# Attention over paged keys: a key page, the new values and two copies change their engine

## The chip, the cores and the metric

The kernel runs on one NeuronCore of a Trainium2 chip. The metric is the device time of one launch in microseconds (us), as the median of several runs. Engines go by these names: TensorE (PE, with its weight loads as PEld), VectorE (DVE), ScalarE (ACT), GpSimd (POOL) and SyncE (SP). A lower case q behind a name (SPq) is that engine's instruction queue.

## The reference, cut to what matters

The network has four layers; the change touches the attention of the last one. There are 32 sequences of 32 new tokens each, 32 query heads and 8 key heads of width 128. Each sequence reads 16 cached pages of 32 tokens through a block table, adds its own new keys and values, and masks the cached part by its length.

```python
q = _rope(_rmsnorm(q, q_norm_w), pos)
k = _rope(_rmsnorm(k, k_norm_w), pos)
kc = k_cache[block_table].reshape(bsz, L, HK, D)       # L = 16 pages x 32 tokens
vc = v_cache[block_table].reshape(bsz, L, HK, D)
k_all = jnp.concatenate([kc, k], axis=1)
v_all = jnp.concatenate([vc, v], axis=1)
...
scores = jnp.einsum('bqhd,bkhd->bhqk', q, k_all) * SCALE
scores = jnp.where(valid[:, None, None, :], scores, -1e+30)
probs = jax.nn.softmax(scores, axis=-1)
o = jnp.einsum('bhqk,bkhd->bqhd', probs, v_all)
return jnp.einsum('bse,de->bsd', o.reshape(bsz, seqlen, HQ * D), Wo)
```

## The kernel before

The kernel is one launch of several phases with a barrier between them. Attention is done in two passes, hh = 0 and 1, of four key heads each. A pass is project_phase (queries, keys and values of all tokens, with the pages of sequence 0 loaded at its end), attend_phase (the loop of this study) and output_phase.

attend_phase goes over 32 sequences b; each has four units m, one per key head. Buffers alternate by s = b % 2. Each engine runs its own program, and semaphores order them. A loop iteration covers two sequences (eight units), with the first iteration written out ahead of the loop ("peeled").

- SyncE (block.sync): read_pages (L1470 on) loads 13 page numbers of the block table into registers with one instruction; the three other pages of a sequence (PG = 3) are gathered by GpSimd. load_pages (L1481) then issues one DMA per page into kq[s], after a wait for qk_done, which counts units whose scores are done. new_values (L1537) loads the new value rows of the sequence before into vn, after a wait for fresh_done (L1638 of two sequences before).
- GpSimd: copies of the indices (L1565, L1566), three gathers of key pages (L1573), a wait for pv_done, four gathers of value rows (L1578).
- TensorE, per unit u: scores of u (L1600, L1602; the first of a sequence wait for all 16 pages and the queries), transposes of the probabilities of u - 2 (L1612), products with the cached values of u - 3 (L1630). In unit 1 the new tokens' probabilities of the sequence before are transposed too (L1619), and in unit 2 they are multiplied with its new values (L1638).
- VectorE, per unit: row minimum of the scores plus mask (L1735), reciprocal of the row sum (L1748), scaling of the probabilities of the unit before (L1752, L1753: fresh and pm). In unit 0 the mask of the sequence comes first (L1729); at the end of unit 1 keep_fresh builds fT (L1760).
- ScalarE, per unit: keep copies the transposed probabilities of two units before out of PSUM (L1676, pT), then the exponential (L1700). In unit 1 fetch copies the queries and new keys of the next sequence from qkT into kq (L1682); in unit 3 out copies the output of the sequence before from PSUM to qkT (L1687).

The semaphore k_in[s] counts the pages that SyncE loaded, kq_ready the fetch copies and o_kept the out copies. One unit of the pass is so set by the order on TensorE:

```python
for m in range(NU):
    scores(i, m, first)
    turn((m - 2) % NU, u - 2)
    ...
    values(i if m >= 3 else i - 1, (m - 3) % NU, u - 3)
```

Of the kernel before, what the change touches and what calls it, by code (L numbers as in the profile page):

```python
# [18 lines left out]
NB, NS, D = 32, 32, 512  # L19
# [18 lines left out]
PAGES, PS, NPP = 64, 32, 16  # L38
# [3 lines left out]
HH = HK // 2  # L42
# [1211 lines left out]
def project_phase(k, hh):  # L1254
# [31 lines left out]
    with nc.Block() as block:  # L1286
        @block.sync
        def _(sp):
            for c in range(KC):
                sp.dma_start(wraw[:, c, :], wsrc[hh, 2, :, c, :]).then_inc(wraw_in[c], 16)  # L1290
            sp.dma_start(tab[:].rearrange("p j t d -> p (j t d)"), dram["ropetab"]).then_inc(tab_in, 16)
            for t in range(TILES):
                sp.wait_ge(v_kept, t + 1)
                for b in range(BPT):
                    sp.dma_start(vdst[t * BPT + b], vs[b * NS:(b + 1) * NS, t % 2, :].rearrange("p (h d) -> p h d", h=HH))\
                        .then_inc(v_out[t % 2], 16)
            for j in range(3, GROUPS):
                for c in range(KC):
                    sp.wait_ge(wlow, (j - 3) * KC + c + 1)
                    sp.dma_start(wraw[:, c, :], wsrc[hh, j, :, c, :]).then_inc(wraw_in[c], 16)  # L1300
            pages = read_pages(k, 0)
            sp.wait_ge(wlow, (GROUPS - 2) * KC)
            load_pages(k, sp, hh, pages, k.kq0, k.k_in0)
            for o in v_out:
                sp.wait_ge(o, 16 * BPT * TILES // 2)
# [161 lines left out]
    k.end_phase(ctx)  # L1467


def read_pages(k, b):  # L1470


    return k.nc.values_load_multi_w_load_instructions(
        k.table[0:1, bass.ds(b * NPP + PG, NPP - PG)], engines=[mybir.EngineType.SP], min_val=0, max_val=PAGES - 1,
        skip_runtime_bounds_check_because="the table is clamped to the pages on the chip")[1]


# [7 lines left out]
def attend_phase(k, hh):  # L1485
# [46 lines left out]
    with nc.Block() as block:  # L1532
        @block.sync
        def _(sp):
            def new_values(b, s):

                sp.dma_start(vn[:, s, :], vnew[bass.ds(b * HH * NS, HH * NS), :]).then_inc(vn_in[s], 16)  # L1537

            def body(i, first):
                for s in range(2):  # L1540
                    b = i * 2 + s
                    if not (first and s == 0):
                        pages = read_pages(k, b)
                        if not first:
                            sp.wait_ge(qk_done, (b - 1) * HH)
                        load_pages(k, sp, hh, pages, kq[s], k_in[s])
                        if not first:
                            sp.wait_ge(fresh_done, b - 1)
                        new_values(b - 1, 1 - s)
            peeled(sp, NB // 2, body)  # L1550
            sp.wait_ge(fresh_done, NB - 2)
            new_values(NB - 1, 1)
            sp.wait_ge(qk_done, (NB - 1) * HH)
            sp.dma_start(wo_raw, dram["wo"][hh, 0:2].rearrange("h p n -> p h n")).then_inc(wo_in, 16)

# [113 lines left out]
        @block.scalar  # L1669
        def _(act):  # L1670
            def keep(m, u):
                us = m % 2
                act.wait_ge(t_done, u + 1)
                if not isinstance(u, int) or u >= 2:
                    act.wait_ge(pv_done, u - 1)
                act.copy(pT[:, us, :], tps[:, 0, :]).then_inc(pT_kept, 1)  # L1676

            def fetch(b, s):

                if not isinstance(b, int) or b >= 2:  # L1680
                    act.wait_ge(qk_done, (b - 1) * HH)
                act.copy(kq[s][:, NPP * HH:, :], k.qkT[:, bass.ds(b, 1)].rearrange("p o h n -> p (o h) n")).then_inc(kq_ready, 1)  # L1682

            def out(b, s):

                act.wait_ge(fresh_done, b + 1)
                act.copy(k.qkT[:, bass.ds(b, 1), HH:, :].rearrange("p o g n -> p (o g n)"), ops[:, s, :]).then_inc(o_kept, 1)  # L1687
            fetch(0, 0)

            def body(i, first, last):  # L1690
                for m in range(NU):
                    us, u = m % 2, i * NU + m
                    s, j = m // HH, i if m >= HH else i - 1
                    if not (first and m < 2):
                        keep((m - 2) % NU, u - 2)
                        act.wait_ge(rv_ready, u - 1)
                    act.wait_ge(low_done, u + 1)
                    if not (first and m < 4):
                        act.wait_ge(t_done, u - 3)
                    act.activation(pm[:, m % 4, :], sm[:, us, 0:KL], ACT.Exp, bias=low[:, us:us + 1], scale=-1.0,  # L1700
                                   accum_out=rs[:, us:us + 1]).then_inc(exp_done, 1)
                    if m % HH == 1 and not (last and s == 1):
                        fetch(i * 2 + s + 1, 1 - s)
                    if m % HH == 3 and not (first and m < HH):
                        out(j * 2 + 1 - s, 1 - s)
            body(0, True, False)
            with act.Fori(1, NB // 2 - 1) as i:
                body(i, False, False)
            body(NB // 2 - 1, False, True)
            keep(NU - 2, NB * HH - 2)  # L1710
            keep(NU - 1, NB * HH - 1)
            out(NB - 1, 1)

        @block.vector
        def _(dve):
            dve.memset(mask[:, CL:KL], 0.0)
            dve.memset(mask[:, KL:], -NEG).then_inc(mask_ready, 1)
            dve.wait_ge(mask_ready, 1)
            dve.wait_ge(blank_done, 1)

            def body(i, first):
                for m in range(NU):
                    s, h, us = m // HH, m % HH, m % 2
                    u, b = i * NU + m, i * 2 + s
                    if h == 0:

                        if not (first and s == 0):
                            dve.wait_ge(low_done, b * HH)
                        dve.tensor_scalar(mask[:, 0:CL], k.c("iota512"), k.klen[:, bass.ds(b, 1)], -NEG,  # L1729
                                          ALU.is_ge, ALU.mult).then_inc(mask_ready, 1)  # L1730
                        dve.wait_ge(mask_ready, b + 2)
                    dve.wait_ge(qk_done, u + 1)
                    if not (first and m < 2):
                        lone_wait(dve, exp_done, u - 1, passed)
                    dve.tensor_tensor_reduce(out=sm[:, us, :].rearrange("p (j n) -> p j n", j=2), in0=sps[:, us, :, 0:CA],  # L1735
                                             in1=mask[:].rearrange("p (j n) -> p j n", j=2), scale=1.0, scalar=3e38,
                                             op0=ALU.add, op1=ALU.min, accum_out=low[:, us:us + 1]).then_inc(low_done, 1)
                    if not (first and m < 1):
                        scale((m - 1) % NU, u - 1, (i if m >= 1 else i - 1) * 2 + ((m - 1) % NU) // HH)
                    j = i if m >= HH else i - 1  # L1740
                    if m % HH == 1 and not (first and m < HH):
                        keep_fresh(j * 2 + 1 - m // HH)

            def scale(m, u, u_batch):

                us = m % 2
                dve.wait_ge(exp_done, u + 1)
                dve.reciprocal(rv[:, us:us + 1], rs[:, us:us + 1]).then_inc(rv_ready, 1)  # L1748
                if m % HH == 0 and (not isinstance(u, int) or u >= 2 * HH):
                    dve.wait_ge(fT_done, u_batch - 1)  # L1750
                dve.wait_ge(rv_ready, u + 1)
                dve.tensor_scalar(fresh[:, m // HH, m % HH, :], pm[:, m % 4, CL:KL], rv[:, us:us + 1], None, ALU.mult)  # L1752
                dve.tensor_scalar(pm[:, m % 4, 0:CL], pm[:, m % 4, 0:CL], rv[:, us:us + 1], None, ALU.mult).then_inc(p_ready, 1)  # L1753

            def keep_fresh(b):

                dve.wait_ge(fT_done, b + 1)
                if not isinstance(b, int) or b > 0:
                    dve.wait_ge(fresh_done, b)
                dve.tensor_tensor(fT[:], bc(tps[:, 1, 0:P], 1, HH), bc(k.c("block4"), 2, P), ALU.mult).then_inc(fT_kept, 1)  # L1760
            peeled(dve, NB // 2, body)
            scale(NU - 1, NB * HH - 1, NB - 1)
            keep_fresh(NB - 1)
    k.end_phase(ctx, True)


# [467 lines left out]
```

## Time and profile before

| what | value |
|---|---|
| median of 3 runs | 1553.81 us (1552.55 to 1560.66) |
| profiled execution, its own time | 1554.41 us |
| its span, first to last instruction | 1552.2 us |
| mean granted TensorE clock | 0.984 |
| PE busy | 1438.6 us (93%) |
| DVE busy | 924.0 us (60%) |
| ACT busy | 710.6 us (46%) |
| POOL busy | 739.5 us (48%) |

The busy times are those of the whole span. The two attention loops lie at about 395 to 740 us and 993 to 1340 us of it. Register loads, semaphores and DMA issues aren't counted as busy, so SyncE has no row here; what it does is read from the order of time of its queue.

### The profile page before, as it was taken

The page shows a single profiled execution, that of the slowest core. Times are in us where ns is not written, and L with a number is a line of the kernel's source. Part 1 is how long each engine was busy: PE and PEld are TensorE (multiplying, and loading weights), DVE is VectorE, ACT ScalarE, POOL GpSimd, SP SyncE. Part 2 cuts the span into 40 slices and gives each one's busy share as a digit, 9 for nine tenths or more (in the row PEclk, how much of TensorE's full clock was granted, in tenths as well). Part 3 has the DMA queues.
Part 4 walks back from the last instruction along what each step waited for, and adds up shares of the span by engine and source line. Part 5 has one row for each costly group of instructions (what it writes and reads, how often), then busy time and mean ns, then how long its engine had stood idle before and what let it go on. Part 6 is the DMA issues. An engine that isn't in the chain of part 4 may idle for free. (4 is left out here: it accounts for less than half of the span.)

```text
span 1552.2 us, 30158 instructions
## 1 busy us (share of the span) xinstructions
PE 1438.6 (93%) x8091; PEld 1186.1 (76%) x8091; DVE 924.0 (60%) x2415; ACT 710.6 (46%) x1924; POOL 739.5 (48%) x860
## 2 busy tenths in 40 slices
PE   2889789999899999999999999899999999899998
PEld 2868447888678888888787888678888888787777
DVE  8634651776566766676442677566666666445443
ACT  1011123666566666666211666556666666322211
POOL 6141241666666667675400566667667676100300
PEclk9989899999999999999999999999999999999999
DMA  5700325100567777776313110277777777311101
GB/s 177 276 33 1 116 67 153 43 28 27 156 194 209 212 202 213 207 209 171 95 47 122 55 48 24 81 201 209 207 202 211 208 212 209 119 47 54 65 27 41
DMA packets 190839, 201.00 MB, mean 129 GB/s; under 512 B 26531, under 2 KB 150467, under 8 KB 189636
## 3 DMA queue, kind: packets, MB, share of 16 engines
q1 hardware_dynamic: 163332, 118.44, 25.5%
q0 software_dynamic: 27456, 81.95, 18.8%
q8 instruction: 24, 0.39, 0.1%
q14 instruction: 27, 0.22, 0.0%
HBM read 189.72 MB, written 10.57 MB: 129 GB/s over the span
## 5 line engine op out<-in xcount | busy, mean ns | idle before, releaser
L1735 DVE CUSTOM_DVE_ANT_0 smin<-sps,mask 128x576 f32<-128x576 f32 x256 | 193.9, 758 | 207.4 <-PE sps L1602 205.6
L1578 POOL DMA_INDIRECT vb<-in_vrows,vidx x256 | 247.4, 966 | 120.9 <-issue 84.1
L1630 PE MATMUL ops<-pT,vb 128*128 128x128 f32 x2048 | 271.3, 276 | 2.0 <-DMA vb<-in_vrows,vidx 2.0
L1454 POOL TENSOR_TENSOR qc<-qc,qs 128x256 f32<-128x256 f32 x160 | 158.6, 1010 | 224.5 <-DVE qs L1434 224.3
L1676 ACT COPY pT<-tps 128x512 f32<-128x512 f32 x256 | 149.8, 585 | 252.0 <-PE tps L1612 249.0
L1630 PEld LDWEIGHTS ops<-pT,vb 128*128 128x128 f32 x2048 | 249.5, 192 | 2.5 <-DMA vb<-in_vrows,vidx 2.5
L1573 POOL DMA_INDIRECT kq<-in_kpages,kidx x186 | 180.4, 970 | 87.9 <-POOL vidx L1566 50.1
L1700 ACT ACTIVATE pm<-smin,low 128x544 f32<-128x544 f32 x256 | 191.8, 749 | 5.0 <-DVE low L1735 4.5
L1600 PE MATMUL sps<-kq 128*128 128x288 f32 x512 | 171.4, 416 | 23.6 <-DMA kq<-in_kpages 20.3
L1316 PE MATMUL pq<-wh,x3h 128*128 128x512 f32 x384 | 158.8, 413 | 4.1 <-PEq L153 4.1
L1612 PE MATMUL tps<-cst,pm 128*128 128x128 f32 x1024 | 154.6, 274 | 3.7 <-DVE pm L1753 3.7
L1602 PE MATMUL sps<-kq 128*128 128x256 f32 x512 | 152.6, 380 | 0.0
L1316 PE MATMUL pq<-wh,x3l 128*128 128x512 f32 x384 | 152.3, 397 | 0.0
L1316 PE MATMUL pq<-wl,x3h 128*128 128x512 f32 x384 | 152.0, 396 | 0.0
L1612 PEld LDWEIGHTS tps<-cst,pm 128*128 128x128 f32 x1024 | 127.2, 141 | 31.5 <-DVE pm L1753 6.6
L1753 DVE TENSOR_SCALAR pm<-pm,rv 128x512 f32<-128x512 f32 x256 | 133.3, 521 | 0.0
L1600 PEld LDWEIGHTS sps<-kq 128*128 128x128 f32 x512 | 82.6, 191 | 62.1 <-issue 56.0
L1386 ACT ACTIVATE kq<-pq 128x128 f32<-128x128 f32 x320 | 84.0, 277 | 86.1 <-PE pq L1316 86.1
L1602 PEld LDWEIGHTS sps<-kq 128*128 128x128 f32 x512 | 97.3, 190 | 26.8
L1875 PE MATMUL acc<-woh,ohi 128*128 128x512 f32 x256 | 101.2, 395 | 7.7 <-DVE olo L1845 7.7
L1875 PE MATMUL acc<-woh,olo 128*128 128x512 f32 x256 | 100.8, 394 | 0.0
L1875 PE MATMUL acc<-wol,ohi 128*128 128x512 f32 x256 | 100.6, 393 | 0.0
(348 smaller groups left out, 2487.9 us busy)
## 6 DMA issues: line engine op xcount, KB each, us to landing
kq<-in_kpages SPq DMA_DIRECT2D x832, 64.0 KB
kq<-in_wqkv SPq DMA_DIRECT2D x48, 256.0 KB, 2.7
toep<-scratch_kpad SPq DMA_DIRECT2D x16, 512.0 KB, 5.2
worw<-in_wo SPq DMA_DIRECT2D x28, 256.0 KB, 2.7
rtab<-scratch_ropetab SPq DMA_DIRECT2D x2, 2048.0 KB, 10.3
scratch_vnew<-qc SPq DMA_DIRECT2D x64, 64.0 KB, 1.8
vb<-in_vrows,vidx POOLq DMA_INDIRECT x256
vn<-scratch_vnew SPq DMA_DIRECT2D x64, 64.0 KB
```

Of the source, the lines that this page charges most:

```text
L1316: last = pe.matmul(pq[:, t % 4, :], x[:, c, t * P:(t + 1) * P], w[:, slot, c, :], start=(i == 0), stop=(i == 3 * KC - 1))
L1454: half = pool.tensor_tensor(cos_part[:, :, o], cos_part[:, :, o], sin_part[:, :, 1 - o], ALU.add)
L1573: pool.indirect_dma_start(kb[s][:, j].rearrange("p h t -> p (h t)"), None, krows, bass.IndirectOffsetOnAxis(kidx[:, s, j:j + 1], 0)).then_ ...
L1578: pool.indirect_dma_start(vb[:, s, c, :], None, vrows, bass.IndirectOffsetOnAxis(vidx[:, s, c:c + 1], 0)).then_inc(v_in[s], 16)
L1600: pe.matmul(sps[:, us, 0, 0:CA].rearrange("p (j t) -> p j t", t=PS), q, kb[s][:, 0:CUT, h, :], start=True, stop=True)
L1602: pe.matmul(sps[:, us, 1, 0:CB].rearrange("p (j t) -> p j t", t=PS), q, kb[s][:, CUT:, h, :], start=True, stop=True).then_inc(qk_done, 1)
L1612: last = pe.transpose(tps[:, 0, c * P:(c + 1) * P], pm[:, us, c * P:(c + 1) * P], k.c("ident"))
L1630: last = pe.matmul(ops[:, s, h * P:(h + 1) * P], vb[:, s, c, h * HD:(h + 1) * HD], pT[:, us, c * P:(c + 1) * P], start=(h == 0 and c == 0) ...
L1676: act.copy(pT[:, us, :], tps[:, 0, :]).then_inc(pT_kept, 1)
L1700: act.activation(pm[:, m % 4, :], sm[:, us, 0:KL], ACT.Exp, bias=low[:, us:us + 1], scale=-1.0, accum_out=rs[:, us:us + 1]).then_inc(exp_d ...
L1735: dve.tensor_tensor_reduce(out=sm[:, us, :].rearrange("p (j n) -> p j n", j=2), in0=sps[:, us, :, 0:CA], in1=mask[:].rearrange("p (j n) -> ...
L1875: last = pe.matmul(acc[:, t, :], o[:, s, cols], w[:, s, :], start=(first and j == 0), stop=(last_head and j == 2))
```

## The change

In attend_phase SyncE reads 12 page numbers instead of 13 and loads 12 pages. ScalarE reads the sixteenth page number itself (value_load) and issues the DMA of that page, in unit 0 after the exponential, for the next sequence. ScalarE also issues the new values, in unit 1 after the exponential, for the sequence in work. The copies fetch and out go from ScalarE to VectorE: fetch stands in unit 2 ahead of the row minimum, out at the end of unit 3; the first fetch stands behind VectorE's masks and its wait for blank_done. VectorE's loop now has its last iteration written out too. The page list that SyncE loads for sequence 0 in project_phase stays complete.

```diff
-            pages = read_pages(k, 0)
+            pages = read_pages(k, 0, NPP)
...
-def read_pages(k, b):
+def read_pages(k, b, end):
...
-        k.table[0:1, bass.ds(b * NPP + PG, NPP - PG)], engines=[mybir.EngineType.SP], min_val=0, max_val=PAGES - 1,
+        k.table[0:1, bass.ds(b * NPP + PG, end - PG)], engines=[mybir.EngineType.SP], min_val=0, max_val=PAGES - 1,
...
         @block.sync
         def _(sp):
-            def new_values(b, s):
-
-                sp.dma_start(vn[:, s, :], vnew[bass.ds(b * HH * NS, HH * NS), :]).then_inc(vn_in[s], 16)
-
             def body(i, first):
                 for s in range(2):
                     b = i * 2 + s
                     if not (first and s == 0):
-                        pages = read_pages(k, b)
+                        pages = read_pages(k, b, NPP - 1)
                         if not first:
                             sp.wait_ge(qk_done, (b - 1) * HH)
                         load_pages(k, sp, hh, pages, kq[s], k_in[s])
-                        if not first:
-                            sp.wait_ge(fresh_done, b - 1)
-                        new_values(b - 1, 1 - s)
             peeled(sp, NB // 2, body)
-            sp.wait_ge(fresh_done, NB - 2)
-            new_values(NB - 1, 1)
...
-            def fetch(b, s):
-
-                if not isinstance(b, int) or b >= 2:
-                    act.wait_ge(qk_done, (b - 1) * HH)
-                act.copy(kq[s][:, NPP * HH:, :], k.qkT[:, bass.ds(b, 1)].rearrange("p o h n -> p (o h) n")).then_inc(kq_ready, 1)
-
-            def out(b, s):
-
-                act.wait_ge(fresh_done, b + 1)
-                act.copy(k.qkT[:, bass.ds(b, 1), HH:, :].rearrange("p o g n -> p (o g n)"), ops[:, s, :]).then_inc(o_kept, 1)
-            fetch(0, 0)
+            def last_page(b, s):
+
+                page = act.value_load(k.table[0:1, bass.ds(b * NPP + NPP - 1, 1)], min_val=0, max_val=PAGES - 1)
+                act.dma_start(kb[s][:, NPP - 1], kpages[bass.ds(page, 1)].rearrange("o p (h t) -> (o p) h t", h=HH)).then_inc(k_in[s], 16)
+
+            def new_values(b, s, first):
+
+                if not first:
+                    act.wait_ge(fresh_done, b - 1)
+                act.dma_start(vn[:, s, :], vnew[bass.ds(b * HH * NS, HH * NS), :]).then_inc(vn_in[s], 16)
...
-                    if m % HH == 1 and not (last and s == 1):
-                        fetch(i * 2 + s + 1, 1 - s)
-                    if m % HH == 3 and not (first and m < HH):
-                        out(j * 2 + 1 - s, 1 - s)
+                    if m % HH == 0 and not (last and s == 1):
+                        last_page(b + 1, 1 - s)
+                    if m % HH == 1:
+                        new_values(b, s, first)
...
         @block.vector
...
+            def fetch(b, s):
+
+                if not isinstance(b, int) or b >= 2:
+                    dve.wait_ge(qk_done, (b - 1) * HH)
+                dve.tensor_copy(kq[s][:, NPP * HH:, :], k.qkT[:, bass.ds(b, 1)].rearrange("p o h n -> p (o h) n"))\
+                    .then_inc(kq_ready, 1)
+            fetch(0, 0)
...
+                    if h == 2 and not (last and s == 1):
+                        fetch(b + 1, 1 - s)
...
+                    if m % HH == 3 and not (first and m < HH):
+                        out(j * 2 + 1 - m // HH, 1 - m // HH)
...
+            def out(b, s):
+
+                dve.wait_ge(fresh_done, b + 1)
+                dve.tensor_copy(k.qkT[:, bass.ds(b, 1), HH:, :].rearrange("p o g n -> p (o g n)"), ops[:, s, :]).then_inc(o_kept, 1)
```

## Rows read from the trace of the kernel before

**Rows 1.** Busy us of each engine in a stretch of the first pass, with DMA share.

```profile
core 0: us, PE busy (x) PEld busy (x) DVE busy (x) ACT busy (x) POOL busy (x), PEclk, DMA share, GB/s
430.00:720.00 290.00, 281.64 (x1860) 241.98 (x1861) 196.07 (x612) 184.32 (x390) 199.59 (x250) 1.00 0.74 208
```

**Rows 2.** Order of time on PE: L1638, first and thirtieth of each pass.

```profile
416.63 1.02 PE L1638 MATMUL ops<-fT,vn 128*128 128x512 f32 x2
...
719.45 1.02 PE L1638 MATMUL ops<-fT,vn 128*128 128x512 f32 x2
...
1011.57 1.02 PE L1638 MATMUL ops<-fT,vn 128*128 128x512 f32 x2
...
1315.80 1.02 PE L1638 MATMUL ops<-fT,vn 128*128 128x512 f32 x2
```

**Rows 3.** The same, one sequence: start us, us, instruction, [idle before <-releaser].

```profile
637.24 1.02 PE L1638 MATMUL ops<-fT,vn 128*128 128x512 f32 x2
...
640.35 0.65 PE L1600 MATMUL sps<-kq 128*128 128x288 f32 x2
...
643.52 0.60 PE L1612 MATMUL tps<-cst,pm 128*128 128x128 f32 x4
...
645.88 0.60 PE L1612 MATMUL tps<-cst,pm 128*128 128x128 f32 x4
...
647.21 1.02 PE L1638 MATMUL ops<-fT,vn 128*128 128x512 f32 x2
...
650.72 0.75 PE L1600 MATMUL sps<-kq 128*128 128x288 f32 x2 [0.24 <-issue]
```

**Rows 4.** Order of time on SyncE's queue.

```profile
642.12 6.54 SPq L1481 DMA_DIRECT2D kq<-in_kpages  x13
648.86 0.33 SPq L1537 DMA_DIRECT2D vn<-scratch_vnew  x1
652.28 6.54 SPq L1481 DMA_DIRECT2D kq<-in_kpages  x13
...
662.68 6.55 SPq L1481 DMA_DIRECT2D kq<-in_kpages  x13
```

**Rows 5.** Waits of SyncE's queue, 400 to 720 us: total us, times, longest.

```profile
SPq L1537 <- PE ops L1638: 5.0, 7, 2.2
```

**Rows 6.** Line 1473, load of page numbers: ns min/median/max, first and last start.

```profile
L1473 SPq TENSOR_LOAD <-table x64: 2664/2673/2887, 327.3 to 1307.6; - x64
```

**Rows 7.** Order of time on DVE in the sequence of rows 3.

```profile
640.83 0.48 DVE L1729 TENSOR_SCALAR mask<-cst,klen 128x512 f32<-128x512 f32 x1
641.65 0.76 DVE L1735 CUSTOM_DVE_ANT_0 smin<-sps,mask 128x576 f32<-128x576 f32 x1 [0.33 <-PE sps L1602]
...
642.68 0.59 DVE L1753 TENSOR_SCALAR pm<-pm,rv 128x512 f32<-128x512 f32 x1
...
645.40 0.68 DVE L1760 TENSOR_TENSOR fT<-tps,cst 128x512 f32<-128x512 f32 x1
```

**Rows 8.** Order of time on ACT in that sequence, unit 0 and the next.

```profile
642.45 0.75 ACT L1700 ACTIVATE pm<-smin,low 128x544 f32<-128x544 f32 x1
...
644.15 0.58 ACT L1676 COPY pT<-tps 128x512 f32<-128x512 f32 x1 [0.86 <-PE tps L1612]
```

**Rows 9.** Order of time on POOL, from one value gather to the next sequence's.

```profile
648.18 0.95 POOL L1578 DMA_INDIRECT vb<-in_vrows,vidx  x1 [0.45 <-issue]
...
656.63 0.95 POOL L1573 DMA_INDIRECT kq<-in_kpages,kidx  x1 [0.30 <-issue]
658.65 0.95 POOL L1578 DMA_INDIRECT vb<-in_vrows,vidx  x1 [1.06 <-PE ops L1630]
```

**Rows 10.** Groups of DVE by form: a copy from PSUM in the output phase.

```profile
L1862 DVE COPY y<-acc 128x512 f32<-128x512 f32 x8 | 5.5, 692 | 2.5 <-PE acc L1875 2.5
```

**Rows 11.** Order of time near the end of the first pass, DVE and POOL.

```profile
727.59 1.35 DVE L1752 TENSOR_SCALAR fresh<-pm,rv 128x32 f32<-128x32 f32 x1
727.63 1.27 POOL L1585 TENSOR_TENSOR wol<-kq,woh 128x512 fp32r<-128x512 f32 x1
```

**Rows 12.** Order of time on PE: first scores of the first pass's second sequence.

```profile
408.06 0.72 PE L1600 MATMUL sps<-kq 128*128 128x288 f32 x2 [2.13 <-DMA kq<-in_kpages]
```

More of the change, by code:

```diff
@@ L1692, in body @@
                     us, u = m % 2, i * NU + m
-                    s, j = m // HH, i if m >= HH else i - 1
+                    s, b = m // HH, i * 2 + m // HH
                     if not (first and m < 2):
@@ L1711, in _ @@
             keep(NU - 1, NB * HH - 1)
-            out(NB - 1, 1)
         @block.vector
@@ L1719, in _, with body @@
             dve.wait_ge(blank_done, 1)
-            def body(i, first):
+            def fetch(b, s):
[4 more added lines that the diff above has]
+            fetch(0, 0)
+            def body(i, first, last):
                 for m in range(NU):
@@ L1760, in keep_fresh @@
                 dve.tensor_tensor(fT[:], bc(tps[:, 1, 0:P], 1, HH), bc(k.c("block4"), 2, P), ALU.mult).then_inc(fT_kept, 1)
-            peeled(dve, NB // 2, body)
+            def out(b, s):
+                dve.wait_ge(fresh_done, b + 1)
+                dve.tensor_copy(k.qkT[:, bass.ds(b, 1), HH:, :].rearrange("p o g n -> p (o g n)"), ops[:, s, :]).then_inc(o_kept, 1)
+            body(0, True, False)
+            with dve.Fori(1, NB // 2 - 1) as i:
+                body(i, False, False)
+            body(NB // 2 - 1, False, True)
             scale(NU - 1, NB * HH - 1, NB - 1)
             keep_fresh(NB - 1)
+            out(NB - 1, 1)
     k.end_phase(ctx, True)
```

## Prediction

> **What bounds the kernel now.** I read four views in this order: the busy time of each engine by stretch, the start times of one matmul that runs once per sequence, the order of time on TensorE and SyncE, and the waits of SyncE's own queue. In the attention loop TensorE counts 281.6 busy us in 290 [rows 1], which looks like an engine at its bound. But the ends of matmuls are modelled and overlap, so the period has to come from starts. The matmul of the new values, L1638, runs once per sequence. From the first to the thirtieth of its starts in the first pass lie 302.82 us, 10.44 per sequence, and in the second pass 304.23, 10.49 [rows 2]. One sequence in which nothing held TensorE up took 647.21 - 637.24 = 9.97 [rows 3]. So about half a microsecond of each sequence is waiting. It stands in front of the first scores of a sequence: from 640.35 to 650.72 are 10.37 instead of 9.97, and the 0.40 too many lie before the scores at 650.72 [rows 3], which need all 16 key pages.
>
> SyncE issues 13 of those pages one by one. It takes 6.54 us for them (0.50 each), issues the new values 0.20 later for 0.33, and starts the next pages at 652.28 and 662.68: cycles of 10.16 and 10.40, 10.28 in the mean [rows 4]. The gap of some 3 us before each batch is mostly one load of 13 registers from the page table, 2.67 us [rows 6]. Is this cycle held up by someone? In 320 us the queue waited for an engine seven times, 5.0 us, all before the new values [rows 5]; over some 30 sequences that is 0.17 each. 10.28 + 0.17 = 10.45 against a measured 10.44: SyncE's queue, issuing without pause, sets the period. Its only waits are for TensorE's L1638, so a late TensorE makes the next pages late too.
>
> **SyncE after the change.** It loses per sequence one page (0.50), the new values with the gap before them (0.53) and one register of 13 (2.67 / 13 = 0.21): 10.28 - 1.24 = 9.04. The wait for fresh_done goes with the new values. At 9.04 against TensorE's 9.97 it runs ahead until it stands at its wait for qk_done. From there twelve pages take 6.04; the last of 13 landed within 2.06 of the end of its issue (648.66 to 650.72) [rows 3, 4], so the pages are there 8.1 after the wait ends and have at least 9.97. That leaves 1.9 us for a late landing, and the stall goes to TensorE's own 9.97, if none of the four parts below is later.
>
> **VectorE.** It gets two copies. The output copy reads PSUM, 128x512: the same form took 0.69 elsewhere [rows 10]. The query copy, 128x640 between SBUF tiles, isn't in the trace on this engine: from below the pm scaling's 0.48 for 512 columns, as the mask shows it, from above 0.69 x 640/512 = 0.86; nearest in kind is the mask, 0.48 x 640/512 = 0.60, which I take [rows 7, 10]. The query copy comes in unit 2 ahead of the row minimum L1735. It starts when fT ends, 645.40 + 0.68 = 646.08, and ends at 646.68; minimum and scaling of the unit before take 1.62 from there (641.65 to 643.27 in unit 0), so 648.30 [rows 7]. TensorE asks for that only after the 1.02 of new values from 647.21 and the next scores, past 648.9 [rows 3]: hidden, with 0.6 to spare; without this cover it costs up to 0.60. The output copy at the end of unit 3 is followed at once by the mask of the next sequence. The mask moves from 640.83 to 641.52 and ends at 642.00, so the minimum starts 0.35 later than 641.65, the pm scaling ends at 643.62 instead of 643.27, and TensorE's transposes at 643.52 wait 0.10 [rows 3, 7]. Bounds: 0 where pm takes 0.48 rather than the 0.59 of this row, 0.25 if the copy costs 0.15 more. I take 0.10.
>
> **ScalarE.** Two copies leave it. I credit nothing: it waits for transposes anyhow, as the keep at 644.15 after an exponential that ended at 643.20 shows [rows 8]. It gets two DMA issues and a load of one register. In unit 1 the new values' issue (0.50 at SyncE's pace) takes the place of the query copy; its wait for fresh_done is for the sequence two before, long done. Behind it are queued the next keep and exponential. In unit 0 the last page goes between the exponential and the keep. Its price c is 0.50 plus the register: from below 0.21, from above the whole 2.67 of the 13-register load if that cost is fixed; one register is nearest to a thirteenth, so c = 0.71 [rows 4, 6]. The exponential, 0.35 later, ends at 643.55; the keep of 0.58 must be done by the transposes of 645.88, so it may begin at 645.30 and c may be 1.75 [rows 3, 8]. Hidden at 0.71. By the Trainium skill (DMA: Bandwidth & Descriptors, Latency and other measured facts) a tensor_load has a floor of about 600 ns; by that c would be 1.10 and the sum the same.
>
> **GpSimd.** Nothing is moved on its queue, but its own cycle is close: from 648.18 its gathers run to 656.63 + 0.95 = 657.58, 9.40, and the next could follow after the usual 0.30: 9.70. It waited 1.06 for TensorE there [rows 9]. Against 9.97 it has 0.27 left. I charge 0.02 to the forecast for gathers that come late.
>
> **Start.** The first query copy moves behind VectorE's wait for the blank matmuls, which delays the first scores by about one copy, 0.60; TensorE waits 2.13 for pages before the second sequence [rows 12], so it is hidden. The shorter page list gives some 0.4 per pass there and at the end.
>
> **Sum.** 9.97 + 0.10 + 0.02 = 10.09. 29 x 10.09 = 292.6: 10.2 us less in the first pass, 11.6 in the second, 0.8 at the ends, 22.6 together. The profiled execution took 1554.4 (its span is 1552.2); its time is within 0.6 of the median of the runs. Forecast: 1532.
>
> **Rivals.** A, GpSimd becomes the bound. VectorE and GpSimd shut each other out: an operation of VectorE on only 32 columns took 1.35 while GpSimd's 1.27 subtraction ran [rows 11]. If the query copy stops a gather for all of its 0.60, GpSimd's cycle is 10.30 and the time 1554.4 - (302.8 - 298.7) - (304.2 - 298.7) - 0.8 = 1544; at 0.86 it is 10.56 and 1559. Against it: VectorE runs the mask and four pm scalings per sequence already, and the gathers beside them take their 0.95 [rows 7, 9]. The Trainium skill (SBUF — State Buffer, Who interferes with whom) says this more sharply: a copy in a 2-port mode takes the port pair that GpSimd shares, and the second to issue blocks fully; the section on its bandwidth-pool intuition gives a DMA from GpSimd that went from about 620 to 3100 ns beside such a copy. By that a gather would be 2.5 longer, the cycle 12.2 and the time 1654. The 1.35 agrees with the exclusion; no gather of rows 9 shows the size.
>
> B, the gain isn't there, since the DMA engines and not the issue set the landing: 1554. The DMA share is 0.74 [rows 1], and the twelve pages now run beside the value gathers. Against it stands that SyncE's own cycle equals the period. The Trainium skill (DMA: Bandwidth & Descriptors, Issuing engines are not separate DMA queues) speaks for B: issuing from several engines only saves the sequencer's time, usually small relative to the transfer. In rows 4 that time is the whole cycle, so here it would be what is saved.
>
> C, slower: ScalarE stands in the register load. With 2.67 c is 3.17, the keep ends at 643.55 + 3.17 + 0.58 = 647.30 and TensorE's transposes of 645.88 stall 1.42, in 62 sequences 88 us: 1620. It decides at c = 1.75, and from c = 2.23, a register load of 1.73, the kernel is over 0.5% slower (30 us over the forecast, 62 x 0.48). For it: the only load in the trace takes 2.67; against it: that one fetches 13.
>
> **How the numbers follow.** Forecast with its own range of 1523 (no stall at all: 29 x 9.97 saves 13.7 and 15.1, and some 2 at the ends) to 1541: 0.66. VectorE's chain 0.15 longer per unit 0 than I have it, 1541 to 1546: 0.06. A, 1544 to 1559: 0.13, half of it faster. B: 0.07. C: 0.08. Half a per cent, 7.8 us, is about what a measurement of this kernel can tell from no change. Faster 0.66 + 0.06 + 0.06 = 0.78, same 0.14, slower 0.08. The range 1522 to 1547 leaves out B, C and half of A, 0.21.
>
> **What would show it.** Right: L1638 in steps of 10.0 to 10.2; SyncE standing at qk_done with a cycle of its own near 9; no wait for pages before the first scores; the mask about 0.7 later behind the output copy. A shows as gathers or index copies of GpSimd over 1.3 and first scores that wait for its gathers; B as first scores that still wait for pages issued early; C as a long register load in ScalarE's queue and transposes that wait for a late keep. I'm wrong if the period stays over 10.3.

## The result and the profile after

| kernel | median of 20 runs | range |
|---|---|---|
| before | 1554.99 us | 1547.86 to 1562.49 |
| changed | 1551.47 us | 1547.49 to 1555.47 |

The ratio is 0.9965 with a 95% interval of 0.9952 to 0.9979: a gain of 0.35%, where 1.4% was forecast. The time lies outside the range of the prediction. The profiled execution of the changed kernel took 1551.55 us, with a span of 1549.4 us.

First the starts of the new values' matmul, now L1629, in the order of time on TensorE; they answer to [rows 2].

```profile
414.23 1.02 PE L1629 MATMUL ops<-fT,vn 128*128 128x512 f32 x2
...
717.99 1.02 PE L1629 MATMUL ops<-fT,vn 128*128 128x512 f32 x2
...
1010.83 1.02 PE L1629 MATMUL ops<-fT,vn 128*128 128x512 f32 x2
...
1312.37 1.02 PE L1629 MATMUL ops<-fT,vn 128*128 128x512 f32 x2
```

Over 29 sequences these are 303.76 us in the first pass, 10.47 each, and 301.54 in the second, 10.40 each. Before it was 10.44 and 10.49. The loop has its old period, but is something else holding it now? Next come the waits in a stretch of the first pass, 430 to 715 us: the total in us, how many, the longest. The first row is of SyncE's own queue.

```profile
SPq L1481 <- PE sps L1593: 39.7, 27, 1.6
```

```profile
PEld tps L1603 <- DVE pm L1754: 18.3, 27, 1.0
PEld sps L1591 <- issue: 13.3, 55, 0.4
...
DVE smin L1734 <- DVE mask L1728: 10.8, 27, 0.5
...
PE tps L1603 <- DVE pm L1754: 7.4, 26, 0.6
```

SyncE stands once per sequence, 1.5 us in the mean, at its wait for the scores: it is ahead, where before it waited seven times and only because TensorE was late [rows 5]. No row names a page as what TensorE waited for. In its place stands a wait that the kernel before hardly had: once per sequence TensorE's transposes wait for VectorE's scaling (pm), and once per sequence VectorE's row minimum (smin) waits for its own mask. The order of time shows where. One sequence on TensorE (start us, us, instruction, [idle before <- releaser]), to be read beside [rows 3]:

```profile
644.92 1.02 PE L1629 MATMUL ops<-fT,vn 128*128 128x512 f32 x2
...
648.03 0.65 PE L1591 MATMUL sps<-kq 128*128 128x288 f32 x2
...
651.75 0.66 PE L1603 MATMUL tps<-cst,pm 128*128 128x128 f32 x4 [0.38 <-DVE pm L1754]
...
655.49 1.02 PE L1629 MATMUL ops<-fT,vn 128*128 128x512 f32 x2
...
658.60 0.65 PE L1591 MATMUL sps<-kq 128*128 128x288 f32 x2
```

And VectorE in the same sequence and at the next change of sequence, to be read beside [rows 7]:

```profile
648.12 0.48 DVE L1754 TENSOR_SCALAR pm<-pm,rv 128x512 f32<-128x512 f32 x1
648.51 0.68 DVE L1766 COPY qkT<-ops 128x512 f32 x1
649.11 0.56 DVE L1728 TENSOR_SCALAR mask<-cst,klen 128x512 f32<-128x512 f32 x1
650.18 0.76 DVE L1734 CUSTOM_DVE_ANT_0 smin<-sps,mask 128x576 f32<-128x576 f32 x1 [0.51 <-DVE mask L1728]
...
651.21 0.48 DVE L1754 TENSOR_SCALAR pm<-pm,rv 128x512 f32<-128x512 f32 x1
...
659.68 0.55 DVE L1728 TENSOR_SCALAR mask<-cst,klen 128x512 f32<-128x512 f32 x1
660.54 0.76 DVE L1734 CUSTOM_DVE_ANT_0 smin<-sps,mask 128x576 f32<-128x576 f32 x1 [0.30 <-DVE mask L1728]
```

The chain is pm, output copy, mask, a gap, row minimum, pm. In the kernel before, an unhindered sequence had its scores at 640.35 and the minimum at 641.65, 1.30 later [rows 3, 7]. Now the minimum comes 2.15 after the scores (648.03 to 650.18) and 1.94 in the next sequence (658.60 to 660.54): late by 0.85 and 0.64. The scaling before had 0.25 in hand before TensorE asked for it (643.27 to 643.52) [rows 3, 7], so TensorE stalls 0.60 and 0.39. Added to 9.97 this is 10.57 and 10.36, the two periods that alternate in this pass: 644.92 to 655.49 is 10.57. In the second pass they are mostly 10.44 and 10.36.

### The profile page after: what moved, and what is told of

It is laid out like the page before. It is cut to its first block and busy times, and to the rows that moved or that the text cites. A ratio compares the mean times of both kernels' runs of the same rounds, so it can differ in the third digit from the quotient of the medians.

```text
span 1549.4 us, 30305 instructions
## 1 busy us (share of the span) xinstructions
PE 1443.8 (93%) x8091; PEld 1181.8 (76%) x8091; DVE 989.9 (64%) x2543; ACT 641.0 (41%) x1797; POOL 733.9 (47%) x860
## 3 DMA queue, kind: packets, MB, share of 16 engines
HBM read 189.72 MB, written 10.57 MB: 129 GB/s over the span
## 5 line engine op out<-in xcount | busy, mean ns | idle before, releaser
L1591 PE MATMUL sps<-kq 128*128 128x288 f32 x512 | 167.9, 410 | 6.3 <-issue 2.5
L1603 PEld LDWEIGHTS tps<-cst,pm 128*128 128x128 f32 x1024 | 122.8, 141 | 60.8 <-DVE pm L1754 41.6
L1754 DVE TENSOR_SCALAR pm<-pm,rv 128x512 f32<-128x512 f32 x256 | 126.1, 492 | 0.0
L1855 DVE TENSOR_TENSOR olo<-qkT,ohi 128x1024 fp32r<-128x1024 f32 x32 | 40.6, 1274 | 98.2 <-ACT ohi L1842 98.2
```

Source lines behind the costliest of these rows:

```text
L1591: pe.matmul(sps[:, us, 0, 0:CA].rearrange("p (j t) -> p j t", t=PS), q, kb[s][:, 0:CUT, h, :], start=True, stop=True)
L1603: last = pe.transpose(tps[:, 0, c * P:(c + 1) * P], pm[:, us, c * P:(c + 1) * P], k.c("ident"))
```

## The experiments

All have the kernel before as their comparison on the same chip: 1553.08 us for the first four, 1552.91 for the others. The first theory is that VectorE's chain at the change of sequence sets the period now. The rivals are the query copy, also moved to VectorE, and transfers or gathers that would hold the period whatever VectorE does.

**out_back: the output copy alone returns to ScalarE** (the added call is in ScalarE's program, the removed one in VectorE's).

```diff
                     if m % HH == 1:
                         new_values(b, s, first)
+                    if m % HH == 3 and not (first and m < HH):
+                        out(b - 1, 1 - s)
...
-                    if m % HH == 3 and not (first and m < HH):
-                        out(j * 2 + 1 - m // HH, 1 - m // HH)
```

> The changed kernel, with only the output copy back on ScalarE, in unit 3 after the exponential. First theory (VectorE's chain at the change of sequence: scaling, output copy, mask, row minimum, which makes TensorE's transposes of unit 3 wait 0.39 to 0.60 us per sequence): the copy's 0.60 us leaves the chain, L1629 comes every 9.97 to 10.05 us instead of 10.36 to 10.57, and the time is 1524 to 1531 us. Rival, the query copy in unit 2 is what makes VectorE late: the time stays at 1551 us. Rival, transfers or GpSimd's gathers hold the period above 10.3 whatever VectorE does: 1545 us or more, with TensorE waiting for pages or gathers instead.

Measured: 1528.15 us, ratio 0.9843 (0.9807 to 0.9879). VectorE's order of time at a change of sequence:

```profile
655.60 0.48 DVE L1736 TENSOR_SCALAR mask<-cst,klen 128x512 f32<-128x512 f32 x1
656.41 0.76 DVE L1742 CUSTOM_DVE_ANT_0 smin<-sps,mask 128x576 f32<-128x576 f32 x1 [0.34 <-PE sps L1593]
```

The row names TensorE again as what the minimum waited for, and in this pass 29 sequences took 291.48 us (420.31 to 711.79), 10.05 each. By the ratios (0.9965 and 0.9843 of the same kernel before) one copy of 0.68 us per sequence is worth 1.2%, some 19 us. The rivals' 1551 and 1545 are out.

**fetch_back: the query copy alone returns to ScalarE** (added and removed as above).

```diff
                     if m % HH == 1:
                         new_values(b, s, first)
+                    if m % HH == 1 and not (last and s == 1):
+                        fetch(b + 1, 1 - s)
...
-                    if h == 2 and not (last and s == 1):
-                        fetch(b + 1, 1 - s)
```

> The changed kernel, with only the query copy back on ScalarE, in unit 1 after the new values. First theory (VectorE's chain at the change of sequence): the copy lay beside TensorE's work in unit 2, so nothing changes, 1549 to 1553 us, and TensorE's wait at the transposes of unit 3 stays. Rival, the query copy is what makes VectorE late: 1524 to 1531 us. Rival, transfers: 1551 us.

Measured: 1549.74 us, ratio 0.9983 (0.9965 to 1.0001), and the wait of the transposes stays (430 to 710 us):

```profile
PEld tps L1603 <- DVE pm L1754: 16.0, 26, 0.7
```

The query copy on VectorE costs next to nothing, as forecast.

**mask_first: both copies on VectorE, the next sequence's mask ahead of the output copy.** The function blank holds the mask of L1728 with its wait for low_done, and unit 0 keeps only the wait for mask_ready.

```diff
                     if m % HH == 1 and not (first and m < HH):
                         keep_fresh(j * 2 + 1 - m // HH)
+                    if m % HH == 3 and not (last and s == 1):
+                        blank(b + 1)
                     if m % HH == 3 and not (first and m < HH):
                         out(j * 2 + 1 - m // HH, 1 - m // HH)
```

> The changed kernel, with VectorE's mask of the next sequence issued ahead of the output copy at the end of unit 3, instead of behind it at the start of unit 0; both copies stay on VectorE. First theory, with the queue's work between the end of the mask and the row minimum (0.30 to 0.51 us) as its largest part: that work runs beside the output copy, the minimum starts right behind the copy, some 0.4 us earlier, and the period falls to 10.0 to 10.1 us, the time to 1526 to 1534 us. If the 1.1 us of the two operations themselves were the whole matter and the queue's work nothing, their order makes no difference: 1549 to 1553 us. Rival, transfers or gathers: 1545 us or more.

Measured: 1528.72 us, ratio 0.9858 (0.9823 to 0.9894). VectorE's order of time:

```profile
650.43 0.48 DVE L1722 TENSOR_SCALAR mask<-cst,klen 128x512 f32<-128x512 f32 x1
650.82 0.69 DVE L1772 COPY qkT<-ops 128x512 f32 x1
651.42 0.75 DVE L1738 CUSTOM_DVE_ANT_0 smin<-sps,mask 128x576 f32<-128x576 f32 x1
```

The same operations in another order give the missing gain. From the start of the first of the two to the minimum it is 0.99 us here and 1.67 in the changed kernel (648.51 to 650.18). Between the end of the mask and the minimum there are again 0.51, but now the copy runs beneath them. So the two operations alone aren't too long for the slack: what makes TensorE wait is the copy together with a gap that nothing covers. Taking away the one (out_back) or covering the other is enough.

**queues_only: the issues move, both copies stay on ScalarE** (the edits of out_back and fetch_back together).

> The change without its copies: the page and the new values are issued from ScalarE, both copies stay on ScalarE as before. First theory: SyncE no longer sets the period, VectorE's chain is that of the kernel before, so L1629 comes every 9.97 to 10.05 us, 1523 to 1530 us, unless ScalarE's load in unit 1 (new values and query copy) makes a keep late. Rival, transfers or gathers hold the period above 10.3: 1545 us or more.

Measured: 1526.15 us, ratio 0.9834 (0.9798 to 0.9869), the lowest median of the study; values_only, out_back and mask_first lie within its interval. 29 sequences of the second pass take 290.02:

```profile
998.93 1.02 PE L1629 MATMUL ops<-fT,vn 128*128 128x512 f32 x2
...
1288.95 1.02 PE L1629 MATMUL ops<-fT,vn 128*128 128x512 f32 x2
```

That is 10.00 each; 28 of the 29 take 9.96 or 9.97, the period at which nothing holds TensorE up [rows 3]. So SyncE's issue was the bound, and moving two of its 14 issues frees nearly the whole stall.

**copies_only: the copies move, SyncE issues all as before.**

```diff
-                        pages = read_pages(k, b, NPP - 1)
+                        pages = read_pages(k, b, NPP)
...
                         load_pages(k, sp, hh, pages, kq[s], k_in[s])
+                        if not first:
+                            sp.wait_ge(fresh_done, b - 1)
+                        new_values(b - 1, 1 - s)
...
-                    if m % HH == 0 and not (last and s == 1):
-                        last_page(b + 1, 1 - s)
-                    if m % HH == 1:
-                        new_values(b, s, first)
```

> The other half of the change: both copies on VectorE as changed, while SyncE issues all 13 pages and the new values again. First theory (VectorE's chain at the change of sequence costs 0.39 to 0.60 us, SyncE's cycle is 10.28): both limits hold at once, L1629's matmul comes every 10.4 to 10.6 us, with waits of the first scores for pages and of the transposes for VectorE in turn, 1551 to 1561 us. Rival, the two stalls add up since each makes the other's engine late: 10.28 + 0.45, 10.7 us, about 1567 us. Rival, the moved issues never gave anything and the copies alone made the changed kernel's small gain: 1549 to 1552 us, without waits for pages.

Measured: 1554.86 us, ratio 1.0006 (0.9991 to 1.0022). The period is 10.48 in the first pass (415.01 to 719.03) and TensorE's waits are those of the changed kernel (430 to 710 us):

```profile
PEld tps L1612 <- DVE pm L1748: 16.5, 26, 0.8
```

The time came as the theory had it, one part did not: the waits did not alternate. With VectorE at 10.36 to 10.57 a SyncE of 10.28 is no longer seen: TensorE waits for no page in this stretch, and in the loop of the second pass for three, 0.31 to 1.67 us. The two limits neither add up nor take turns; the longer one holds. That the copies alone made the changed kernel's small gain is out too: here there is none, 1.0006 against 0.9965, and the moved issues by themselves give queues_only's 0.9834.

**dve_unrolled: the changed kernel with VectorE's loop written out.**

```diff
-            with dve.Fori(1, NB // 2 - 1) as i:
+            for i in range(1, NB // 2 - 1):
                 body(i, False, False)
```

> The changed kernel with VectorE's loop written out in full, so that its waits and addresses are constants; the same operations in the same order. Theory: the 0.30 to 0.51 us between the end of the mask and the row minimum is queue work (register arithmetic and waits against registers) that no operation covers; the gap becomes the 0.22 us that the written-out last iteration shows, the period about 10.28, and the time about 9 us less than the changed kernel's, 1540 to 1545 us. Rival, the gap is the time in which the mask's own semaphore comes back and has nothing to do with registers: 0.30 and more stays, 1549 to 1553 us.

Measured: 1543.19 us, ratio 0.9931 (0.9907 to 0.9954). VectorE's order of time:

```profile
648.70 0.48 DVE L1728 TENSOR_SCALAR mask<-cst,klen 128x512 f32<-128x512 f32 x1
649.39 0.76 DVE L1734 CUSTOM_DVE_ANT_0 smin<-sps,mask 128x576 f32<-128x576 f32 x1 [0.21 <-DVE mask L1728]
```

The gap is 0.21 where it was 0.30 and 0.51, and the period 10.31 (417.81 to 716.79). The waits between the mask and the minimum are against registers in the loop and against constants here. In the changed kernel one register operation for the wait for the scores (L1731) stands right behind the mask's end in each sequence; in the first it is (ns: min, median, max)

```profile
L1731 DVEq FUSED_REGOPS  x1: 53/53/53, 649.7 to 649.7; - x1
```

and in the next an ALU_OP of 40 ns at 660.3. Here there is none. These 0.04 to 0.05 us are only a part of the 0.09 and 0.30 by which the gap shrinks; the rest, and the 0.21 that stay, are not taken apart. That writing the loop out shortens the gap is shown, and the rival that 0.30 and more stays is out; how much of it is register work isn't shown. The mask is shorter too, 0.48 for 0.56. Together it is worth 8 us by the medians and, over the 29 sequences of both passes, 8.4 us in the traces (4.78 and 3.58); the ratios, whose intervals just touch, give 0.34% or some 5 us.

**values_only and page_only: one of the two issues moves, the copies stay on ScalarE.** The first, against queues_only:

```diff
-                        pages = read_pages(k, b, NPP - 1)
+                        pages = read_pages(k, b, NPP)
...
-                    if m % HH == 0 and not (last and s == 1):
-                        last_page(b + 1, 1 - s)
```

> Of the change only the new values go to ScalarE's queue; SyncE issues all 13 pages, both copies stay on ScalarE. Theory: SyncE's cycle loses 0.53 us and its wait for fresh_done, 10.28 to 9.75, just under TensorE's 9.97; the period falls to 9.97 to 10.05 with a few late pages, 1525 to 1533 us. Rival, the page is needed as well, since at 9.75 a late landing is never made up: 10.1 to 10.3, 1534 to 1546 us.

The second, against queues_only as well:

```diff
                         load_pages(k, sp, hh, pages, kq[s], k_in[s])
+                        if not first:
+                            sp.wait_ge(fresh_done, b - 1)
+                        new_values(b - 1, 1 - s)
...
-                    if m % HH == 1:
-                        new_values(b, s, first)
```

> Of the change only the sixteenth page goes to ScalarE's queue; the new values stay on SyncE with their wait, both copies stay on ScalarE. Theory: SyncE's cycle loses 0.71 us, 10.28 to 9.57, but the wait for fresh_done before the new values still ties it to TensorE: its pages then start about 1 us after a sequence does and land near 9.4 of 9.97, so the period falls to 9.97 to 10.1 with more late pages than when both move, 1526 to 1536 us. Rival, the tie through fresh_done was most of the loss: 1540 us or more.

Measured: values_only 1528.00 us, ratio 0.9837 (0.9815 to 0.9859); page_only 1533.14, 0.9877 (0.9853 to 0.9901). Either brings SyncE under TensorE. With the new values left on SyncE its queue waits once per sequence (430 to 710 us):

```profile
SPq L1537 <- PE ops L1638: 14.7, 28, 1.3
```

That pages are late more often then was expected, and is hardly shown: the profiled execution was the fastest of the four, 1527.80, and after the first two sequences TensorE waits in it once for a page of SyncE's. Its periods are 10.08 in the mean of the first pass (412.20 to 704.65). Some of its periods are up to 0.4 longer without a row that says why, and what makes the other three executions slower was not traced.

```profile
426.51 0.75 PE L1600 MATMUL sps<-kq 128*128 128x288 f32 x2 [0.63 <-DMA kq<-in_kpages]
```

## Why the prediction was wrong

**Right: the bound.** SyncE's queue set the period, and after the change it runs ahead with 27 waits for the scores. Taking their 1.47 in the mean from the period of 10.47 leaves 9.00 for its own cycle, where 9.04 was forecast. queues_only shows the predicted value of this step by itself: 9.97 plus one disturbance per pass.

**Right: the query copy.** It takes 0.65 in the mean, where 0.60 was taken, and is hidden in unit 2: the row minimum behind it still waits for TensorE.

```profile
653.70 0.66 DVE L1714 COPY kq<-qkT 128x640 f32 x1
654.55 0.76 DVE L1734 CUSTOM_DVE_ANT_0 smin<-sps,mask 128x576 f32<-128x576 f32 x1 [0.19 <-PE sps L1593]
```

The interval of fetch_back (0.9965 to 1.0001) overlaps that of the changed kernel (0.9952 to 0.9979).

**Right: ScalarE.** The load of one register, bounded by 0.21 and 2.67, took 0.28. The rows are those of L1671 (ns: min, median, max) and the order of time of ScalarE's engine and queue:

```profile
L1671 ACTq TENSOR_LOAD <-table x62: 273/278/471, 399.4 to 1308.0; - x62
```

```profile
650.98 0.75 ACT L1690 ACTIVATE pm<-smin,low 128x544 f32<-128x544 f32 x1 [0.73 <-DVE low L1734]
...
651.76 0.35 ACTq L1672 DMA_DIRECT2D kq<-in_kpages  x1
652.51 0.59 ACT L1667 COPY pT<-tps 128x512 f32<-128x512 f32 x1 [0.69 <-PE tps L1603]
```

Load and issue are done 0.40 before the keep, which waits for TensorE. The floor of 600 ns that the Trainium skill gives (DMA: Bandwidth & Descriptors, Latency and other measured facts) is twice what this load took; the measurement decides. Rival C is out.

**Right: GpSimd.** It waits for TensorE before the value gathers as before [rows 9], and the gathers beside the two new copies take 0.96 and 0.97 in the mean (430 to 715 us):

```profile
L1569 POOL DMA_INDIRECT vb<-in_vrows,vidx x109 | 105.4, 967 | 53.9 <-issue 27.5 <-PE ops L1621 26.5
L1564 POOL DMA_INDIRECT kq<-in_kpages,kidx x82 | 78.8, 961 | 39.1 <-POOL vidx L1557 22.6 <-issue 16.5
```

Rival A is out, and with it the lengthening of gathers that the Trainium skill describes (SBUF — State Buffer, A bandwidth-pool intuition that's wrong); it is not seen here. Rival B is out by queues_only. By the section of the Trainium skill that was named with B (DMA: Bandwidth & Descriptors, Issuing engines are not separate DMA queues) only issue time is saved, and that is usually small relative to the DMA itself. That it is issue time fits the runs; that it is small doesn't fit here, where it was worth 27 us by the medians.

**Wrong: the output copy, a term of the sum that was mis-sized.** The prediction had found the chain, the place and the victim, TensorE's transposes of unit 3, but put the stall at 0.10, at most 0.25. It measured 0.39 and 0.60. Two of its numbers held: the copy took 0.68 for 0.69, and the mask ended where it was put, 1.64 after the start of the scores (648.03 to 649.67) for 1.65; that it took 0.56 for 0.48 was made up by its start 0.08 before the copy's end. That the slack of 0.25 fits the stalls so closely is partly luck: the scaling behind the minimum took 0.48 here and not the 0.59 of [rows 7], so its end was 0.74 late and not 0.85, but TensorE's transposes began 0.06 after it and took 0.66 for 0.60.

What failed is the gap between the end of the mask and the row minimum, which the text took as nothing: the mask was to end at 642.00 and the minimum to start at 641.65 + 0.35. It is 0.30 and 0.51. In the kernel before, the minimum also began 0.34 after the mask's end, and the row named TensorE's scores as what ended the idle time [rows 7]. I read that as a wait for TensorE, free to be used up. Beneath it VectorE's queue worked through its waits, and where that takes longer than TensorE the row doesn't say so. out_back, where VectorE's order at this place is that of the kernel before, shows it in two sequences that follow each other (VectorE's rows, and the second half of the scores on TensorE):

```profile
484.37 0.49 DVE L1736 TENSOR_SCALAR mask<-cst,klen 128x512 f32<-128x512 f32 x1
485.36 0.76 DVE L1742 CUSTOM_DVE_ANT_0 smin<-sps,mask 128x576 f32<-128x576 f32 x1 [0.51 <-PE sps L1593]
...
495.11 0.76 DVE L1742 CUSTOM_DVE_ANT_0 smin<-sps,mask 128x576 f32<-128x576 f32 x1 [0.33 <-PE sps L1593]
```

```profile
484.33 0.59 PE L1593 MATMUL sps<-kq 128*128 128x256 f32 x2
...
494.30 0.59 PE L1593 MATMUL sps<-kq 128*128 128x256 f32 x2
```

In the second the minimum starts 0.22 after the scores end (494.89 to 495.11). In the first it starts 0.44 after them (484.92 to 485.36), although both rows name TensorE. The gaps, 0.51 and 0.33, are close to those that the changed kernel has behind its mask, 0.51 and 0.30. So they don't come with the output copy; without it the slack covers them.

With the minimum 0.64 and 0.85 late instead of 0.35, the period is 10.36 to 10.57 in place of 10.09: 29 sequences take 0.94 us more than before in the first pass and 2.69 less in the second, where 10.2 and 11.6 less were forecast. Outside the steady loop the first pass gained at its start, where the first L1629 is 2.40 earlier (416.63 to 414.23); in the traces of the other versions it starts between 412.20 and 420.31, so this isn't put down to the change.

Rival range and chances failed with it: I had given this chain 0.06 for being 0.15 longer and never asked what the gap itself was.

## What to carry to other kernels

When a stall goes, the next is set by whichever chain has the least slack, so the slack of each must be known as well as that of the engine that is relieved. An idle time in a trace is free only as far as nothing else runs beneath it, and the releaser that its row names can have been done long before: where a short gap recurs at nearly the same length in front of an instruction with several waits, price it as queue work that stays when the wait named is gone. Work added to an engine can stand between an operation and the wait for its own result, as the mask ahead of the output copy shows: the same operations, 1.1% apart by the ratios (0.9965 and 0.9858).

## What the runs showed of the hardware that was not expected

A wait for an own result inside a loop, against a register, left 0.30 to 0.51 us between two operations of VectorE, and 0.21 with constants. Why the larger gap is 0.51 in the first pass and 0.38 in the second, and 0.38 in both in fetch_back, stays open. The smaller one, of every other sequence, is 0.29 to 0.31 in all of them.

Once near the middle of each pass GpSimd paused about 2 us before a value gather, in every kernel of the study, the one before too; most passes have a second such pause near their end:

```profile
567.57 0.95 POOL L1578 DMA_INDIRECT vb<-in_vrows,vidx  x1 [2.09 <-issue]
```

Where TensorE is the bound, the key gathers of the next sequence come late after the pause in the middle, and this one period is 10.78 to 11.05; it is the disturbance that queues_only still has. Its cause wasn't tried.

The query copy took 0.65 us in the mean in the changed kernel and 0.48 in out_back. That fits VectorE standing behind a gather of GpSimd rather than the other way round, but was not tested.
